# Layer 0 attention: complements by shift, one chunk on the plain mask, three and two VectorE compares

## What was changed

The mask's code becomes 192 (bits 7 and 6, -2.0 in fp8). In layer 0 a compare gives 0x7F or 0x80 in place of sign codes, so that the AND leaves 0x40 (2.0, in T) or 0x80 (-0.0, not in T) at a neighbour and 0 elsewhere. U is then made from T alone: one shift right by a bit and an AND with 0x4040 on 16-bit words, in place of the XOR with the mask. Only chunk 0 keeps the plain mask (and takes the T matmul of 198 columns); chunks 1 to 7 make U. VectorE compares tiles 3, 7 and 15 in even heads, 3 and 15 in odd ones. The lowest bit of the scores is set on one side and cleared on the other, in the first transform, so that no sum is exactly zero. The bias of the output projection is loaded at the end of the attention into a free part of the score rows, which leaves room for the larger `u_buf`. Layer 1 keeps its compares, AND and XOR, with the new code.

```diff
 ONE8 = 56
+TWO8 = 192
+BIG = 2.0 ** 60
...
-                    act.activation(shift[:, 0, b, :].unsqueeze(2), neg_s2[:, :, hs], ACT.Copy).then_inc(act_shift, 1)
+                    if mean is None:
+                        act.activation(shift[:, 0, b, :].unsqueeze(2), neg_s2[:, :, hs], ACT.Copy, scale=-BIG,
+                                       bias=1024.0).then_inc(act_shift, 1)
...
                         act.activation(t_buf[:, half, jt, :].bitcast(i8), s1[:, b, half * QN:(half + 1) * QN],
-                                       ACT.Sign, bias=shift[:, 0, b, jt:jt + 1], scale=-1.0
+                                       ACT.Sign if mean is not None else ACT.Identity, bias=shift[:, 0, b, jt:jt + 1],
+                                       scale=-1.0 if mean is not None else BIG
...
+                            how = (127.0, ALU.is_le, ALU.add) if mean is None else (float(TWO8), ALU.is_gt, ALU.mult)
                             nc.vector.tensor_scalar(t_buf[:, half, jt, :], s1[:, b, half * QN:(half + 1) * QN],
-                                                    shift[:, 1, b, jt:jt + 1], float(ONE8), ALU.is_gt,
-                                                    ALU.mult).then_inc(done, 1)
+                                                    shift[:, 1, b, jt:jt + 1], *how).then_inc(done, 1)
...
                 dve.wait_ge(t_ready, NC * u + c + 1)
-                nc.vector.tensor_tensor(words(u_buf[:, half, at:at + CH, :]), words(t_buf[:, half, jts, :]),
-                                        words(mask[:, jts, half * QN:(half + 1) * QN]),
-                                        ALU.bitwise_xor).then_inc(u_ready, 1)
+                if mean is None:
+                    nc.vector.tensor_scalar(words(u_buf[:, half, at:at + CH, :]), words(t_buf[:, half, jts, :]), 1, 0x4040,
+                                            ALU.logical_shift_right, ALU.bitwise_and).then_inc(u_ready, 1)
...
-                                    others = mask[:, jt, query].bitcast(fp8)
+                                    others, other_values = mask[:, jt, query].bitcast(fp8), minus
...
+            def part_scores(n):
+                dve.wait_ge(s_out, GROUP * n + GROUP)
+                low_half = words(sc[:, GROUP * n:GROUP * n + GROUP, :])[:, :, 0::2]
+                nc.vector.tensor_scalar(low_half[:, :, 0:S2], low_half[:, :, 0:S2], 0xFFFE, None,
+                                        ALU.bitwise_and).then_inc(parted, 1)
+                nc.vector.tensor_scalar(low_half[:, :, S2:SC], low_half[:, :, S2:SC], 1, None,
+                                        ALU.bitwise_or).then_inc(parted, 1)
...
-            attend(0, "a0", 16, 32, 1, (0, 2, 4), (7, 15), (1, 3), v0, prefetch=prefetch)
+            attend(0, "a0", 16, 32, 1, (0,), ((3, 7, 15), (3, 15)), (1, 5), v0, prefetch=prefetch,
+                   prefetch_late=[(out_b, b_out.partition_broadcast(P))])
```

More of the change, by code:

```diff
@@ L69, in attention @@
     bd, ratio, neg_s2, sh, zr, lift, inv_n, shift, one_minus_e = small
-    act_tiles = [jt for jt in range(NT) if jt not in dve_tiles]
-    NA, ND = len(act_tiles), len(dve_tiles)
+    act_tiles = [[jt for jt in range(NT) if jt not in tiles] for tiles in dve_tiles]
+    ND = sum(len(tiles) for tiles in dve_tiles)
     QN, QT = N // UNITS, NT // UNITS
@@ L126, in part_tiles, with compared_before @@
         return slice(0, NT) if part is None else slice(NT // 2 * part, NT // 2 * (part + 1))
+    def compared_before(tiles, m, b, half):
+        n = [UNITS * len(own) for own in tiles]
+        return (n[0] + n[1]) * m + n[0] * b + len(tiles[b]) * half
     def loaded_count(m, b):
@@ L194, in unit @@
                     hs = slice(h, h + 1) if isinstance(m, int) else bass.ds(h, 1)
-                    act.activation(shift[:, 0, b, :].unsqueeze(2), neg_s2[:, :, hs], ACT.Copy).then_inc(act_shift, 1)
+                    if mean is None:
+                        act.activation(shift[:, 0, b, :].unsqueeze(2), neg_s2[:, :, hs], ACT.Copy, scale=-BIG,
+                                       bias=1024.0).then_inc(act_shift, 1)
+                    else:
+                        act.activation(shift[:, 0, b, :].unsqueeze(2), neg_s2[:, :, hs], ACT.Copy).then_inc(act_shift, 1)
                     act.wait_ge(act_shift, 2 * m + b + 1)
@@ L205, in unit @@
                     for jt in range(CH * c, CH * (c + 1)):
-                        if jt not in act_tiles or (first_unit and jt in first_dve_tiles):
+                        if jt not in act_tiles[b] or (first_unit and jt in first_dve_tiles):
                             continue
                         act.activation(t_buf[:, half, jt, :].bitcast(i8), s1[:, b, half * QN:(half + 1) * QN],
-                                       ACT.Sign, bias=shift[:, 0, b, jt:jt + 1], scale=-1.0
+                                       ACT.Sign if mean is not None else ACT.Identity, bias=shift[:, 0, b, jt:jt + 1],
+                                       scale=-1.0 if mean is not None else BIG
                                        ).then_inc(first_compared if first_unit else act_compared, 1)
@@ L216, in unit @@
                 if first_unit:
-                    act.sem_inc(act_compared, NA)
+                    act.sem_inc(act_compared, len(act_tiles[0]))
             for b in range(2):
@@ L293, in compare @@
                 first_unit = isinstance(m, int) and m == 0 and b == 0 and half == 0
-                if UNITS == 1 and c < NC - 1 and any(jt // CH == c for jt in dve_tiles):
+                if UNITS == 1 and c < NC - 1 and any(jt // CH == c for jt in dve_tiles[b]):
                     dve.wait_ge(chunk_done, (NC - 1) * (2 * m + b) + c + 1)
-                for tiles, done in ((dve_tiles, dve_compared), (first_dve_tiles, extra_compared)):
+                for tiles, done in ((dve_tiles[b], dve_compared), (first_dve_tiles, extra_compared)):
                     if tiles is first_dve_tiles and not first_unit:
@@ L314, in masks @@
                 first_unit = isinstance(u, int) and u == 0
-                na = sum(jt < (c + 1) * CH and not (first_unit and jt in first_dve_tiles) for jt in act_tiles)
-                nd = sum(jt < (c + 1) * CH for jt in dve_tiles)
+                na = sum(jt < (c + 1) * CH and not (first_unit and jt in first_dve_tiles) for jt in act_tiles[b])
+                nd = sum(jt < (c + 1) * CH for jt in dve_tiles[b])
                 if first_unit:
@@ L322, in masks @@
                 else:
-                    dve.wait_ge(act_compared, NA * u + na)
+                    dve.wait_ge(act_compared, compared_before(act_tiles, m, b, half) + na)
                 if nd:
-                    dve.wait_ge(dve_compared, ND * u + nd)
+                    dve.wait_ge(dve_compared, compared_before(dve_tiles, m, b, half) + nd)
                 nc.vector.tensor_tensor(t, t, mk, ALU.bitwise_and).then_inc(t_ready, 1)
@@ L335, in rest @@
                 dve.wait_ge(t_ready, NC * u + c + 1)
-                nc.vector.tensor_tensor(words(u_buf[:, half, at:at + CH, :]), words(t_buf[:, half, jts, :]),
-                                        words(mask[:, jts, half * QN:(half + 1) * QN]),
-                                        ALU.bitwise_xor).then_inc(u_ready, 1)
+                if mean is None:
+                    nc.vector.tensor_scalar(words(u_buf[:, half, at:at + CH, :]), words(t_buf[:, half, jts, :]), 1, 0x4040,
+                                            ALU.logical_shift_right, ALU.bitwise_and).then_inc(u_ready, 1)
+                else:
+                    nc.vector.tensor_tensor(words(u_buf[:, half, at:at + CH, :]), words(t_buf[:, half, jts, :]),
+                                            words(mask[:, jts, half * QN:(half + 1) * QN]),
+                                            ALU.bitwise_xor).then_inc(u_ready, 1)
             def drain(u, half, g, with_mean=False):
@@ L538, in unit @@
                                     others = u_buf[:, half, own_rank(jt, u_chunks), rows(it)].bitcast(fp8)
+                                    other_values = NT + jt
                                 nc.tensor.matmul(out_t, t_tile, t_values, start=(jt == 0 and first_in_bank), stop=False)
                                 last = nc.tensor.matmul(psum[:, it * TW + W3:it * TW + 2 * W3], others,
-                                                        moving(b, slice(NT + jt, NT + jt + 1)),
+                                                        moving(b, slice(other_values, other_values + 1)),
                                                         start=False, stop=(jt == NT - 1 and last_in_bank))
@@ L602, in first_transform @@
 def first_transform(nc, tag, x_dram, adj_t, w_dram, wt_dram, a_dram, v, mask, e_col, w, wt, a_blk, w_parts, xs, adj, acc, e_row,
-                    ones8, one_hot, xn, h_parts, stats, mv, var_eps, half, rstd, sc, s_rows, s1_first, top, g, x_loaded, ident, ps, sem):
```

(24 more changed lines are left out.)

## The program it belongs to

```python
scores = score1[:, :, None] + score2[:, None, :]                # [head, i, j], an outer sum
scores = leaky_relu(scores, negative_slope=0.2)
scores = scores + (1.0 - adj)[None, :, :] * MASK_VAL
attn = softmax(scores, axis=-1)
hidden = einsum('hij,jhd->ihd', attn, seq).reshape(N, D_IN)
hidden = hidden @ W_out + b_out
return elu(hidden)
```

## Baseline

| what | value |
|---|---|
| time, median of 3 | 1145.3 us |
| the profiled execution: its own time | 1144.11 us |
| its span in the trace | 1142.3 us |
| granted TensorE clock, share of full, 200 to 500 us | 1.00 |
| PE busy, 300 to 400 us | 98.64 of 100 us |
| DVE busy, 300 to 400 us | 97.00 of 100 us |
| ACT busy, 300 to 400 us | 97.37 of 100 us |
| one head of layer 0 (RECIPROCAL at 304.04 to RECIPROCAL at 332.63) | 28.59 us |

### Profiler output for the unedited kernel

How to read it: one execution, slowest core, us unless ns; L and a number is a source line. 1 busy time by engine, 2 the same in 40 slices (tenths; PEclk the granted TensorE clock), 3 DMA queues, 4 the chain that set the end, 5 groups by cost and what they waited for, 6 DMA issues and landing times. The chain is left out here.

```text
span 1142.3 us, 31886 instructions
## 1 busy us (share of the span) xinstructions
PE 1094.0 (96%) x14072; PEld 1063.9 (93%) x14072; DVE 971.1 (85%) x1082; ACT 839.5 (73%) x754; POOL 41.2 (4%) x65
## 2 busy tenths in 40 slices
PE   7998899999999999999889989999999999999797
PEld 7988899999999999999779989999999999999786
DVE  4769999999999999999487758898988988986666
ACT  4877999999999999994233337966967869664453
POOL 1100000000000000000012230000000000000000
PEclk8998999999999999999899999999999999999999
DMA  9934111011111101100022211000101001010412
GB/s 350 333 130 165 39 39 39 39 39 39 39 39 39 39 40 39 39 39 3 20 93 75 74 38 40 38 2 38 39 1 38 13 26 38 1 38 20 148 46 102
DMA packets 21566, 70.17 MB, mean 61 GB/s; under 512 B 2880, under 2 KB 3264, under 8 KB 16448
## 3 DMA queue, kind: packets, MB, share of 16 engines
q1 hardware_dynamic: 21440, 68.23, 16.7%
HBM read 59.64 MB, written 8.59 MB: 60 GB/s over the span
## 5 line engine op out<-in xcount | busy, mean ns | idle before, releaser
L539 PE MATMUL ps<-a0parts,a0t_buf 128*128 128x99 bf16 (+1 forms) x4096 | 448.9, 224 | 6.9 <-DVE sums L351 5.6
L209 ACT ACTIVATE a0t_buf<-s,a0shift 128x2048 int8<-128x2048 f32 x222 | 422.9, 1989 | 10.9 <-PE ps L540 8.7
L539 PEld LDWEIGHTS ps<-a0parts,a0t_buf 128*128 128x128 fp8e4 x4096 | 383.2, 96 | 9.1 <-issue 8.7
L539 PE MATMUL ps<-a1parts,a1t_buf 128*128 128x195 bf16 x2048 | 362.0, 250 | 3.0 <-issue 3.0
L540 PE MATMUL ps<-a1parts,a1u_buf 128*128 128x195 bf16 x2048 | 362.0, 249 | 0.0
L209 ACT ACTIVATE a1t_buf<-s,a1shift 128x1024 int8<-128x1024 f32 x253 | 264.7, 1134 | 1.3 <-ACT a1shift L195 1.2
L540 PE MATMUL ps<-a0parts,a0u_buf 128*128 128x99 bf16 x2560 | 241.3, 207 | 0.0
L540 PEld LDWEIGHTS ps<-a0parts,a0u_buf 128*128 128x128 fp8e4 x2560 | 235.8, 96 | 0.0
L540 PE MATMUL ps<-a0parts,mask 128*128 128x99 bf16 x1536 | 214.9, 208 | 0.0
L539 PEld LDWEIGHTS ps<-a1parts,a1t_buf 128*128 128x128 fp8e4 x2048 | 197.0, 96 | 3.4 <-issue 3.4
L540 PEld LDWEIGHTS ps<-a1parts,a1u_buf 128*128 128x128 fp8e4 x2048 | 196.8, 96 | 0.0
(11 more groups left out here) (179 smaller groups left out, 1308.9 us busy)
## 6 DMA issues: line engine op xcount, KB each, us to landing
s<-s_rows SPq DMA_DIRECT2D x22, 1024.0 KB, 4.8
t_adj<-in_adj_t SPq DMA_DIRECT2D x16, 1024.0 KB, 7.6
t_xs<-in_x SPq DMA_DIRECT2D x16, 256.0 KB, 5.2
m_xs<-in_x SPq DMA_DIRECT2D x16, 256.0 KB, 2.7
x<-m_xs SPq DMA_DIRECT2D x16, 256.0 KB, 2.0
mask<-x SPq DMA_DIRECT2D x4, 1024.0 KB, 9.1
out<-mask SPq DMA_DIRECT2D x8, 512.0 KB, 2.8
t_wt<-in_wt_seq SPq DMA_DIRECT2D x1, 1024.0 KB, 6.8
```

The source lines that it names most:

```text
L209: act.activation(t_buf[:, half, jt, :].bitcast(i8), s1[:, b, half * QN:(half + 1) * QN], ACT.Sign, bias=shift[:, 0, b, jt:jt + 1], scale=- ...
L539: nc.tensor.matmul(out_t, t_tile, t_values, start=(jt == 0 and first_in_bank), stop=False)
```

## Forecast, written ahead of the run

Three nearly full engines were taken to bound layer 0, VectorE longest afterwards by a little; 1.7 to 2.2 us less a head over 16 heads gave 27 to 35 us, hence 1117 us, range 1107 to 1131 us.

## On the chip

Faster: a run takes 1.4% less time than it did.

| what | before | after |
|---|---|---|
| time, median | 1145.73 us (4 runs, 1143.46 to 1147.96) | 1130.06 us (4 runs, 1129.3 to 1132.22) |
| ratio | | 0.986, 95% interval 0.9838 to 0.9881 |
| profiled execution: time, span | 1144.11, 1142.3 us | 1130.63, 1128.8 us |
| VectorE's first operation of the attention of layer 0 | 88.61 us | 95.41 us |
| its first operation of the next stage | 557.24 us | 543.75 us |

The kernel became 15.7 us faster, 1.4%. The profiled executions, which differ by 13.5 us, divide it: the attention of layer 0 shrank from 468.6 to 448.3 us, by 20.3 us, but it begins 6.8 us later, and the stretch behind it took the same time. (In the traces of the experiments that stretch took 585.9 to 588.9 us with the same code, so a stage read from a single trace can be some us off.) The change gave more in one stage than the total shows, and took some back in the stage before.

A forecast was written before the change was run, and what follows sets the result against it.

The forecast's parts named there:

- Fewer columns on TensorE: TensorE in layer 0: two plain-mask chunks at 4.4 us become 2.95 us, 2.8 us less, from 28 to about 25.2 us a head.
- The claim that a gain needs all three engines to shrink: Steady part of layer 0: DVE 97.0, ACT 97.4 and PE 98.6 of 100 us busy, no single one sets the pace.
- ScalarE's half tile less: ScalarE in layer 0: 14 tiles of 1.91 us become 13.5, so 26.9 to 25.9 us a head with the shift.
- The price of the new operation: VectorE's shift-and-mask in layer 0, one tensor source: 0.65 to 0.75 us, about 0.6 us in a stream; XOR 1.22 us.
- the way to the slower side: Shift-and-mask only at the XOR's rate, 1.14 us: VectorE needs 30.2 us a head, kernel near 1170 us; slower 0.11.
- Which engine sets the pace afterwards: Layer 0 after the change: VectorE longest by a little at 26.4 us; three-compare heads favour ScalarE, two-compare heads VectorE.
- the length of a head, 26.4 to 26.9 us from 28.6: Layer 0's steady part: VectorE's 27.7 us become 26.4 us, so a head shortens by 1.7 to 2.2 us.
- The starting point: One head in the steady part of layer 0 taken as 28.6 us, from one RECIPROCAL to the next.
- The step on the first stage, under 1 us: Splitting the scores adds eight small VectorE operations in the first stage, under 1 us on the path.

## Afterwards

### Why the prediction was right in direction and range, and where its sum was off

The prediction was 1117 us, 1107 to 1131 us, by 27 to 35 us less in layer 0 and under 1 us more in the first stage. Measured were 1130.06 us, in the range by 1 us: 15.7 us gained where about 28 were forecast. Two terms were too hopeful in the same direction, and that the range still held is partly luck. The chances did worse: 0.86 stood on faster and 0.03 on the same time, and 1.4% is a small gain, below the 2% at which a time is called faster here.

- **The main cause of the gain.** Fewer columns on TensorE, together with a complement that is cheap on VectorE. The change took two of three key chunks off the plain mask, where TensorE has a matmul of 198 columns beside one of 99. With three plain-mask chunks put back alone, the kernel took 1146.45 us, 0.9999 of the kernel before, and TensorE was busy 200.00 of 200 us. With the XOR put back alone (in seven chunks) it took 1186.88 us, 38 us more than the kernel before beside it. In the attention of layer 0 the two chunks gave 14.2 of the 20.3 us: it takes 448.3 us after, 462.6 us with three plain chunks, 468.6 us before.
- **The claim that a gain needs all three engines to shrink.** It did not hold strictly. With TensorE's columns as before and only VectorE and ScalarE lighter, a head still fell from 28.38 to 27.81 us and the attention by 6.0 us; there TensorE stopped it. Of the 1.35 us a head of the whole change, 0.57 us came this way and 0.78 us from the columns. ScalarE's half tile less was not tried alone; its 26 us a head lie below the measured 27.03 us, and 14 tiles in each head would need about 26.9 us, so nearly the same. What it gave stays open.
- **The price of the new operation.** Forecast as 0.65 to 0.75 us, from float32 operations of one and of two sources (their ratio alone, 0.43 to 0.69, gives 0.76 us); it took 0.69 us against 1.22 us for the XOR. The price was right, and with it the way to the slower side: with the operation at the XOR's price the forecast was 30.2 us a head, 1170 us for the kernel; the XOR in all seven chunks gave 30.76 us and 1187 us.
- **Which engine sets the pace afterwards.** VectorE was named, by a little, and that was right. With VectorE's compare of one tile left out in each head and the work of the others unchanged, two heads fell from 54.06 to 51.95 us and the kernel to 1114.13 us. TensorE's clock is not behind it: in three traces with the same attention code the granted clock from 200 to 400 us was 0.99, 0.97 and 1.00, and two heads took 54.0 to 54.1 us in each.
- **The step that failed most: the length of a head, 26.4 to 26.9 us from 28.6.** The forecast took 27.7 us of VectorE's busy time out of a head of 28.6 us, changed it by the cost of each operation to 26.4 us, and let the new period begin there. The busy time was well estimated (193.02 us in 200, which is 26.1 us in a head of 27.03). But 0.94 us a head of idle time stays beside it, about as much as in the kernel before (193.66 us in 200, 0.90 us a head) and with the XOR put back (0.84 us). Two thirds of it follow the last step of splitting the values, where VectorE's queue waits for that step to end before it goes on to the next AND: 0.86 or 0.41 us in turn, 6.4 us in ten waits from 200 to 480 us. The kernel before has the same pauses at the same place, 0.9 or 0.4 us in turn, 6.5 us in ten. So the forecast could have read them in the profile before, and left them out. With VectorE setting the pace this idle time is part of the period. No run removed the pauses, so their worth is read from the traces only. The starting point was also 0.2 us too high: heads alternate between 28.2 and 28.6 us, and the forecast read one of the long ones. So the gain of a head was 1.35 us and not 1.7 to 2.2, and that of the attention 20.3 us and not 27 to 35.
- **The step on the first stage, under 1 us.** The eight small VectorE operations that set or clear the lowest bit of the scores are 0.2 us each, and the forecast took them as hidden. But TensorE's transposes of the scores wait for them, and VectorE reached them only behind the statistics and the normalisation of the next tile. That was four waits of about 0.9 us. With them left out the kernel took 1126.5 us, with them moved ahead of the statistics 1126.39 us, both about 3.6 us under 1130.06 us. The cost was their place in the queue.
- **What stays open.** In the profiled executions the attention begins 6.8 us later. Of these, 2.65 us lie ahead of the first scores (22.62 and 25.27 us), where no changed operation stands on the path. Six executions of kernels with the same code up to there had the first scores between 22.42 and 25.27 us, so this part is a difference of executions; the medians of the times differ by 2.2 us more than the two spans, which fits. The granted clock goes with it: from 16 to 30 us it was 0.82 and 0.81 in the two earliest of all seven traces (first scores at 22.42 and 22.62 us) and 0.67 and 0.68 in the two latest (25.21 and 25.27 us). What keeps it low for longer in some executions is not shown.

### What to carry to other kernels

When several engines are nearly full, list for each what a unit of work needs with the waits that the profile shows inside its own queue, and not only its busy time: the gain ends at the next engine's period, idle gaps included. Compare an experiment stage by stage too: with three plain chunks the whole kernel seemed to have gained nothing, while one stage was 6.0 us shorter and the others longer. That the kernel took 38 us more with XORs in the added chunks shows that a change which removes work from one engine by adding it to another pays only if the added form is cheap there; price that form by a row with the same number of tensor sources. And a tiny operation that another engine waits for costs its place in the queue: put it ahead of longer work that nobody waits for.

### What the runs showed of the hardware that was not expected

- A 16-bit shift and AND in one VectorE instruction (128x2048, one tensor source) took 691 ns, with about 0.60 us from its start to that of the next operation; the two-source AND on the same shape took 1213 ns, with 1.14 us from start to start.
- TensorE's pairs of 99 columns, with new fp8 weights each time, went by at 46 ns a matmul at the full clock (the 2.4 GHz level); a pair of 198 and 99 columns took 137 ns. TensorE's floor of 27.81 us a head with three plain chunks is the sum of these: a chunk has 32 pairs, so 3 x 4.37 + 5 x 2.95 us = 27.9 us.
